# A four-layer graph network on one core: the loop over trips of eight steps written out as 135 straight-line steps

**Profiler page.** How to read it: one execution, slowest core, us unless ns; L and a number is a source line. 1 busy time by engine, 2 the same in 40 slices (tenths; PEclk the granted TensorE clock), 3 DMA queues, 4 the chain that set the end, 5 groups by cost and what they waited for, 6 DMA issues and landing times.

```text
span 1665.1 us, 38131 instructions
## 1 busy us (share of the span) xinstructions
PE 1604.1 (96%) x9632; PEld 1406.6 (84%) x9632; DVE 1389.6 (83%) x6675; ACT 1219.8 (73%) x3469; POOL 831.7 (50%) x1802
## 2 busy tenths in 40 slices
PE   5999999999999999999999999999999999999995
PEld 4788888888888888888888888888888888888884
DVE  5788888888888888888888888888888888888884
ACT  4677777777777777777777777777777777777772
POOL 1455555554554554554554554554554554554551
PEclk9999999999999999999999999999999999999998
DMA  4010110110110111011011011011011011011000
GB/s 131 21 38 30 31 37 29 30 37 29 30 36 29 30 34 32 29 35 32 29 35 32 29 35 32 29 32 35 29 32 35 29 32 35 29 32 35 29 16 14
DMA packets 78654, 55.62 MB, mean 33 GB/s; under 512 B 9168, under 2 KB 78160, under 8 KB 78544
## 3 DMA queue, kind: packets, MB, share of 16 engines
q1 hardware_dynamic: 78544, 54.63, 10.9%
HBM read 37.82 MB, written 16.78 MB: 33 GB/s over the span
## 4 chain that ended last, share of the span: by engine, by line
PE 90%; issue 4%; DVE 4%; ACT 2%; POOL 0%; DMA 0%; DVEq 0%; ACTq 0%; SPq 0%; POOLq 0%
PE bank L855 82%; PE bank L925 2%; PE bank L991 1%; PE bank L900 1%; PE bank L898 1%; PE bank L1007 1%; PE bank L949 1%; PE bank L944 1%; DVE y L831 0%; DVE h3t_lo L795 0%; ACT adjm_t L467 0%; ACT z_exp L508 0%; DVE inc_t L686 0%; DVE stats L629 0%; ACT bank L509 0%
## 5 line engine op out<-in xcount | busy, mean ns | idle before, releaser
L361 POOL TENSOR_TENSOR rstd<-var_eps,minus_half 128x1 f32<-128x1 f32 x640 | 347.7, 549 | 749.3 <-DVE var_eps L638 738.9
L452 ACT ACTIVATE h<-x,shift,rstd 128x256 f32<-128x256 f32 x384 | 231.0, 602 | 2.0 <-POOL shift L368 1.9
L529 ACT ACTIVATE r<-r 128x512 f32<-128x512 f32 x128 | 80.8, 631 | 176.4 <-DVE r L779 176.4
L855 PE MATMUL bank<-w_hi,h1t_hi 128*128 128x258 f32 (+1 forms) x512 | 206.9, 404 | 1.1 <-DVE h1t_lo L737 1.1
L368 POOL TENSOR_SCALAR shift<-mean_var,rstd 128x1 f32<-128x1 f32 x640 | 165.6, 264 | 70.0 <-POOL rstd L361 66.8
L855 PE MATMUL bank<-w_hi,h1t_lo 128*128 128x258 f32 (+1 forms) x512 | 173.9, 340 | 0.0
L855 PE MATMUL bank<-w_lo,h1t_hi 128*128 128x258 f32 (+1 forms) x512 | 173.1, 338 | 0.0
L629 DVE BATCH_NORM_STATS2 stats<-x 128x6 f32<-128x256 f32 x384 | 160.5, 418 | 0.0
L855 PE MATMUL bank<-w_hi,sz_hi 128*128 128x256 f32 x512 | 155.3, 303 | 1.2 <-DVE sz_lo L784 1.2
L855 PEld LDWEIGHTS bank<-s_sums,zn 128*128 128x128 f32 x1024 | 132.8, 192 | 15.1 <-ACT zn L452 6.5
L855 PE MATMUL bank<-w_hi,sz_lo 128*128 128x256 f32 x512 | 144.9, 283 | 0.0
(11 more groups left out here) (148 smaller groups left out, 5472.9 us busy)
## 6 DMA issues: line engine op xcount, KB each, us to landing
x_in<-x SPq DMA_DIRECT2D x128, 128.0 KB, 2.1
out<-y SPq DMA_DIRECT2D x128, 128.0 KB, 1.7
adj_t<-adj_tr SPq DMA_DIRECT2D x128, 64.0 KB, 1.8
adj_in<-adj SPq DMA_DIRECT2D x128, 64.0 KB, 1.9
w<-wk SPq DMA_DIRECT2D x3, 256.0 KB, 3.9
w<-w0t SPq DMA_DIRECT2D x2, 256.0 KB, 2.9
w<-w1t SPq DMA_DIRECT2D x1, 512.0 KB, 5.2
w_raw<-w2t SPq DMA_DIRECT2D x1, 512.0 KB, 5.3
```

The source lines that it names most:

```text
L361: pool.tensor_tensor(r, var_eps[n][:, g.s:g.s + 1], minus_half[:], ALU.pow)\
L452: act.activation(dst, src, func, bias=shift[n][:, g.s:g.s + 1], scale=rstd[n][:, g.s:g.s + 1]).then_inc(done, 1)
L529: act.activation(r1[:], r0[:], ACT.Relu).then_inc(r1_done, 1)
L855: mm = pe.matmul(dst, a, b, start=start and i == 0, stop=stop and i == len(pairs) - 1, skip_group_check=not (start and stop))
```

**Timings so far.**

| what | value |
|---|---|
| time, median of 3 | 1669.49 us (1668.62 to 1670.12) |
| span of the profiled execution | 1665.1 us |
| TensorE (PE) busy | 1604.1 us, 96% |
| VectorE (DVE) busy | 1389.6 us, 83% |
| ScalarE (ACT) busy | 1219.8 us, 73% |
| GpSimd (POOL) busy | 831.7 us, 50% |
| instructions recorded | 38131 |
| data moved by the DMA queue q1 | 54.63 MB, 10.9% of 16 engines |
| instructions moved, queues q14 and q8 | 0.82 MB in 100 packets and 0.16 MB in 10 packets, 0.2% and 0.0% |

**Reference program.**

```python
h = jnp.maximum(_layernorm(x, axis=-1), 0.0)
x = x + _L0_gnn_ref(h, adj, L0_gnn_W)        # relu([h, adj h / deg] W^T)
h = jnp.maximum(_layernorm(x, axis=-1), 0.0)
x = x + _L1_gnn_ref(h, adj, L1_gnn_Wv, L1_gnn_bv, L1_gnn_aw, L1_gnn_ab, L1_gnn_Wk, L1_gnn_bk)
                                             # attention-weighted transition, two hops, three products
h = jnp.maximum(_layernorm(x, axis=-1), 0.0)
x = x + _L2_gnn_ref(h, adj, L2_gnn_W1, L2_gnn_b1, L2_gnn_gamma, L2_gnn_beta, L2_gnn_W2, L2_gnn_b2)
                                             # two hypergraph convolutions with a layer norm between
h = jnp.maximum(_layernorm(x, axis=-1), 0.0)
x = x + _L3_gnn_ref(h, adj, nodemask, L3_gnn_Wqk, L3_gnn_Wv)
                                             # linear attention score, softmax over nodes, times v
```

**Change tried.**

`run_steps` writes out all 135 steps for every engine instead of eight steps, a loop and seven steps. With that every graph number is a Python integer: all waits are on constants, slices are fixed, and waits that only the loop form needed (`constant_wait`, one value for all trips) fall away. The order of the pieces, the tiles and the arithmetic stay as they are.

```diff
 P = 128
 SLOTS = 4
-LOOP_STEPS = 8
 EPS = 1e-5
 DEPTH = 6
-
-
-FIRST_LOOP_STEP = 8
 
 
 class Graph:
@@ -51,40 +27,29 @@
 def in_flight(t, k, back, graphs):
 
 
-    if isinstance(t, int) and not 0 <= t - back < graphs:
+    if not 0 <= t - back < graphs:
         return None
     return Graph(t - back, (k - back) % SLOTS)
 
 
 def wait(eng, sem, count):
 
-    if not isinstance(count, int) or count > 0:
+    if count > 0:
         eng.wait_ge(sem, count)
 
 
 def first_use(eng, g, sem, count):
 
-    if isinstance(g.n, int) and g.n == 0:
+    if g.n == 0:
         eng.wait_ge(sem, count)
 
 
-def constant_wait(eng, sem):
-
-
-    eng.wait_ge(sem, 1)
-
-
 def run_steps(eng, step, graphs, setup=()):
 
 
-    for t in range(FIRST_LOOP_STEP):
+    for t in range(graphs + DEPTH + 1):
         if t < len(setup):
             setup[t]()
-        step(t, t % SLOTS)
-    with eng.Fori(FIRST_LOOP_STEP, graphs - LOOP_STEPS + 1, LOOP_STEPS) as t0:
-        for k in range(LOOP_STEPS):
-            step(t0 + k, k % SLOTS)
-    for t in range(graphs, graphs + DEPTH + 1):
         step(t, t % SLOTS)
 
 
@@ -95,7 +60,7 @@
     H = w1t.shape[1]
     HC = H // P
     K = bk.shape[0]
-    assert N == P and F == 2 * P and H == 2 * F and K == 3 and (G - FIRST_LOOP_STEP) % LOOP_STEPS == 0
+    assert N == P and F == 2 * P and H == 2 * F and K == 3
     SCORE_SCALE = float(F) ** -0.5
 
     with ExitStack() as ctx:
@@ -275,8 +240,7 @@
 
         def loaded(eng, sems, g):
 
-            count = ((g.n - g.s) // SLOTS + 1) * 16 if isinstance(g.n, int) else (g.n - g.s) * 4 + 16
-            eng.wait_ge(sems[g.s], count)
+            eng.wait_ge(sems[g.s], (g.n // SLOTS + 1) * 16)
 
         block = ctx.enter_context(nc.Block())
 
@@ -363,7 +327,6 @@
 
             def shift_of(n, g):
 
-                constant_wait(pool, consts_done)
                 pool.wait_ge(rstd_done[n], g.n + 1)
                 pool.tensor_scalar(shift[n][:, g.s:g.s + 1], mean_var[n][:, g.s, 0:1],
                                    rstd[n][:, g.s:g.s + 1], -1.0, ALU.mult, ALU.mult)\
@@ -465,7 +427,7 @@
                 first_use(act, g, mask_in, 16)
                 loaded(act, adj_t_loaded, g)
                 act.activation(adjm_t[:, g.s, :], adj_t[:, g.s, 1:1 + N], ACT.Copy,
-                               scale=mask_sb[:, bass.ds(g.n, 1)]).then_inc(adjm_done, 1)
+                               scale=mask_sb[:, g.n:g.n + 1]).then_inc(adjm_done, 1)
 
             def l0_copies(g):
                 act.wait_ge(l0_transposed, g.n + 1)
@@ -629,7 +591,6 @@
                 dve.bn_stats(stats[n][:], src).then_inc(stats_done[n], 1)
 
             def norm_mean(n, g):
-                constant_wait(dve, consts_done)
                 dve.wait_ge(stats_done[n], g.n + 1)
                 dve.bn_aggr(mean_var[n][:, g.s, :], stats[n][:]).then_inc(aggr_done[n], 1)
 
@@ -804,7 +765,7 @@
 
             def gate_scale(g):
                 dve.wait_ge(w_raw_done, g.n + 1)
-                dve.tensor_scalar(w_col[:], w_raw[:], mask_scaled[:, bass.ds(g.n, 1)], None, ALU.mult)\
+                dve.tensor_scalar(w_col[:], w_raw[:], mask_scaled[:, g.n:g.n + 1], None, ALU.mult)\
                     .then_inc(w_done, 1)
 
             def row_max(g):
@@ -824,9 +785,7 @@
             def result(g):
                 dve.wait_ge(p_done, g.n + 1)
 
-                if not isinstance(g.n, int):
-                    dve.wait_ge(y_stored[g.s2], (g.n - g.s2) * 8)
-                elif g.n >= 2:
+                if g.n >= 2:
                     dve.wait_ge(y_stored[g.s2], g.n // 2 * 16)
                 dve.scalar_tensor_tensor(y[:, g.s2, :], B3[:, F:2 * F], p_col[:], x3[:, g.s, :],
                                          ALU.mult, ALU.add).then_inc(y_done, 1)
```

**After the run.** Change in run time: -1.7%.

The kernel written out takes 1640.68 us (1640.21 to 1641.13, 4 runs), the kernel before 1669.13 us (1668.62 to 1670.12, 4 runs). The ratio is 0.9827, with a 95% interval of 0.9813 to 0.9841: 28.45 us less.

A forecast was written before the change was run, and what follows sets the result against it. TensorE was taken to set the pace inside a trip, losing 1.90 us at each of 14 jumps back; 1669.5 - 26.6 = 1643 us, 8 times in 10 between 1637 and 1655 us.

The forecast's parts named there:

- The period of a trip against eight steps: TensorE's chain, one h3t_lo after a jump to the next: 100.29 us against 98.39 us for eight steps, so 1.90 us a jump.
- The number of jumps: Loop of 120 steps in trips of eight: 15 trips, so 14 jumps back, all removed by the change.
- Entering and leaving the loop: Already straight-line; TensorE's sixteen products take 3.73 and 3.74 us there without a break, so these places give nothing.
- The sum: Whole kernel: 14 jumps at 1.90 us give 26.6 us, taken from 1669.5 us to reach 1643 us.
- Register arithmetic and repeated waits: Wait arithmetic and repeated constant waits, on engines that TensorE outlasts in every step of a trip: counted as nothing.
- The other side: Instruction queues: engines run dry, stand as at a jump every four steps; 61 us return, 1704 us; slower overall given 0.06.

**Why the prediction was right.**

**The main cause.** VectorE stood 2.74 us on average at each of the loop's 14 jumps back, with nothing to wait for that the profile names ("issue"), because the start of its trip was no longer held and had to be brought in again. VectorE writes the tile h3t_lo early in its step, and TensorE needs it for the second group of products of its own; the time between is shorter than the stop, so 1.9 to 2.0 us of each stop reached TensorE, which otherwise runs without a gap. Without the jumps the time fell from 1669.13 to 1640.68 us. That it is VectorE's jump alone is shown by two runs: VectorE alone written out gave 1641.41 us, VectorE alone left in the loop 1670.72 us. That it is the fetch and not the jump is shown by trips of four steps: with 29 jumps instead of 14, and 271 VectorE instructions in a trip instead of 536, VectorE's stop was gone, the instruction queues moved nothing between 200 and 1500 us, and the kernel took 1642.9 us. With trips of eight steps they moved about six packets a trip, one of them inside each of VectorE's 14 stops.

**The period of a trip against eight steps.** The forecast read one trip from the chain, 100.29 us, and the pace inside it, 12.30 us a step, and took the difference, 1.90 us, as the price of a jump. Over the 120 steady steps the traces give 26.32 / 14 = 1.88 us. This held because TensorE's pace inside a trip was its own: the straight-line kernel takes 12.29 us a step over the same 120 steps (1474.89 us). The forecast gave no reason for the stop and needed none, since every jump went; as a price of any jump the 1.90 us would have failed, as 29 jumps of trips of four steps cost 0.13 us over the 120 steps.

**The number of jumps.** The forecast counted 14, not the 16 waits for h3t_lo that TensorE's list names. VectorE's "issue" line has exactly 14; the other two waits belong to the drain, the last seven steps, and are there after the change too. Entering and leaving the loop was taken to cost nothing, and no cost shows: the stretch ahead of the loop was 0.96 us shorter before than after, and the one behind it 0.4 us longer.

**The sum.** 26.6 us were forecast, 28.45 us measured between the medians, and 25.8 us between the profiled spans. The forecast rested on one execution, and that one was short for its kernel: a span of 1665.1 us, where the timed runs of the kernel before span 1665.3 to 1670.2 us. Most of the 1.9 us between forecast and medians goes with TensorE's granted clock and not with the jumps. The four runs of the kernel written out have a mean of 0.992; 19 further runs of the kernel before (median 1669.34 us) lie between 0.988 and 0.992, and the six of them at 0.992 have a median of 1667.7 us, 27.0 us above the kernel written out. That VectorE's stops were longer in executions without a trace isn't shown.

**Register arithmetic and repeated waits counted as nothing.** Trips of four steps keep them on every engine and took 1642.9 us, so they and 29 jumps together are worth at most about 2 us; over the 120 steady steps of the traces it is 0.13 us (1475.02 against 1474.89 us).

**The other side: engines that run dry in straight-line code.** Should engines stand for a jump's price once every four steps, as every instruction must now be brought in, the forecast had 1704 us, and it gave this little chance. The straight-line kernel moved 2.20 MB of instructions instead of 0.98 MB, and VectorE's waits on "issue" came down to 0.2 us in all. Fetching ahead in a straight line cost nothing that shows.

The Trainium skill says in "Runtime: NRT & Kernel Launch", section Instruction fetch mechanics, that most engines hold 512 instructions, in two blocks of 256 (16 KiB) that are fetched ahead in sequence, and that a taken branch to a place outside those two blocks waits for a fetch. By that rule a VectorE trip of 536 instructions can't be held and one of 271 can, and the traces agree: a stop of 2.74 us with the one, none with the other. They agree as well that running straight on across blocks is hidden (0.2 us of "issue" waits of VectorE in all). VectorE's trip of 536 instructions at 64 bytes is an estimated 34 KB, which touches at least three blocks, 49 KB; the instruction queues moved about 48 KB a trip. ScalarE's trip of 370 instructions, in trips of twelve steps, did stop, 2.81 us a jump, though it is under 512; a trip that touches three blocks would by the rule not be held, but no run here shows where the blocks begin. The 64 bytes of an instruction come from the Trainium skill, "Vector Engine (DVE) Microarchitecture Reference", section Instruction fetch and dispatch (NX sequencer).

**What to carry to other kernels.**

In a hardware loop, take the period of a trip from the chain and set it against the pace inside the trip: the difference times the jumps is what the jumps cost. An engine with an "issue" wait as often as there are jumps is a suspect, and no more: here VectorE had 14 of 2.74 us and GpSimd 14 of 0.2 us, and only VectorE's reached TensorE. Leaving one engine alone in the loop, or taking it alone out, settles it. It is then enough to write out that engine's program, or to shorten its trip: half as many steps gave back all but 2 us here with twice the jumps. A longer trip with fewer jumps need not be better: with twelve steps ScalarE began to stop too, and nine jumps cost as much as fourteen.

**What the runs showed that was not expected.**

Halving the trip is as good as having no loop. Over the 120 steady steps 29 jumps cost 0.13 us, where 14 jumps of trips twice as long cost 26.32 us. The medians differ by 2.2 us (1642.90 against 1640.68 us), and in the profiled runs that difference lies in the drain, where the granted clock was lower. And the price of a jump isn't one engine's alone: with trips of twelve steps VectorE and ScalarE stood at once, 2.9 and 2.8 us, and TensorE, released now by ScalarE's late copy, lost 2.86 us a jump over the steady steps instead of 1.88 us.
